# A mixture-of-experts stage interleaved with the last attention batch

**Trace summary.** How to read it: one execution, slowest core, us unless ns; L and a number is a source line. 1 busy time by engine, 2 the same in 40 slices (tenths; PEclk the granted TensorE clock), 3 DMA queues, 4 the chain that set the end, 5 groups by cost and what they waited for, 6 DMA issues and landing times. The chain is left out here.

```text
span 746.2 us, 13075 instructions
## 1 busy us (share of the span) xinstructions
PE 620.9 (83%) x3404; PEld 396.3 (53%) x3404; DVE 547.8 (73%) x1164; ACT 528.2 (71%) x1410; POOL 469.2 (63%) x489
## 2 busy tenths in 40 slices
PE   6599999999999999999995610199989999999295
PEld 4245454445454554455442310188888988889142
DVE  6979888888898788988898440377777877778036
ACT  5569989888999898889894220167766777676157
POOL 5045355977868868768686676027767666667482
PEclk9799999999999999999997755589999999999698
DMA  8533853356435643555346011313333323332197
GB/s 268 168 75 89 221 133 86 93 134 156 100 80 137 152 97 95 135 142 129 89 109 155 27 57 46 102 35 95 91 95 94 92 86 93 88 91 77 23 390 268
DMA packets 60402, 87.55 MB, mean 117 GB/s; under 512 B 9946, under 2 KB 30085, under 8 KB 60332
## 3 DMA queue, kind: packets, MB, share of 16 engines
q1 hardware_dynamic: 51100, 69.77, 34.8%
q0 software_dynamic: 8704, 16.93, 7.8%
q10 hardware_dynamic: 528, 0.02, 0.0%
HBM read 25.70 MB, written 24.29 MB: 67 GB/s over the span
## 5 line engine op out<-in xcount | busy, mean ns | idle before, releaser
L1228 POOL DMA_INDIRECT expert_results<-yw,G x144 | 142.9, 992 | 95.6 <-ACT yw L1202 49.1
L834 POOL TENSOR_TENSOR Sv<-Sv,qs 128x512 f32<-128x512 f32 x128 | 158.4, 1269 | 70.4 <-DVE Sv L413 64.7
L842 POOL DMA_INDIRECT routed_rows<-tr,slot x128 | 125.1, 977 | 59.3 <-issue 35.4
L413 DVE TENSOR_TENSOR_SCAN Sv<-bank,kv 128x512 f32<-128x512 f32 x128 | 146.1, 1205 | 1.5
L289 PE MATMUL bank<-Sv,red 128*128 128x512 f32 x256 | 130.9, 618 | 9.5 <-POOL Sv L834 8.9
L1076 PE MATMUL bank<-w,hid 128*128 x576 | 87.6, 289 | 0.0
L1186 ACT ACTIVATE thi<-bank,ns 128x256 f16<-128x256 f32 x72 | 34.1, 474 | 70.9 <-PE bank L1040 70.4
L1050 PE MATMUL bank<-thi,w1hi 128*128 128x256 f16 x288 | 79.7, 277 | 0.0
L1052 PE MATMUL bank<-tlo,w1hi 128*128 128x256 f16 x288 | 79.6, 276 | 0.0
L1051 PE MATMUL bank<-thi,w1lo 128*128 128x256 f16 x288 | 79.6, 276 | 0.0
L432 DVE TENSOR_TENSOR kv<-kv,bank 128x1024 f32<-128x1024 f32 x64 | 75.4, 1214 | 2.2 <-DMA kv<-vw 1.9
(11 more groups left out here) (209 smaller groups left out, 1268.3 us busy)
## 6 DMA issues: line engine op xcount, KB each, us to landing
kv<-vw SPq DMA_DIRECT2D x128, 256.0 KB, 5.0
G<-routed_rows SPq DMA_DIRECT2D x72, 130.0 KB, 2.2
Y<-expert_results SPq DMA_DIRECT2D x16, 512.0 KB, 10.3
tr<-tr SPq DMA_DIRECT2D x16, 256.0 KB, 2.6
out_dram<-X SPq DMA_DIRECT2D x16, 256.0 KB, 4.2
expert_results<-yw,G POOLq DMA_INDIRECT x144, 2.3
routed_rows<-pad SPq DMA_DIRECT2D x16, 130.0 KB, 2.8
w<-in_L_ffn_mlp_w_dram SPq DMA_DIRECT2D x1, 2048.0 KB, 17.0
```

Of the source, the lines that this page charges most:

```text
L413: dve.tensor_tensor_scan(Sv[:, v], B_D[:], kv[:, v], 0.0, ALU.mult, ALU.add).then_inc(s_scan, 1)
L834: pool.tensor_tensor(Sv[:, v], Sv[:, v], qs[:, b % 2], ALU.mult).then_inc(s_qS, 1)
L842: pool.indirect_dma_start(rows, bass.IndirectOffsetOnAxis(ap=slot[:, g % 2, h * C + c, k:k + 1], axis=0), tr[:, r, c, k, :], None).then_in ...
L1228: pool.indirect_dma_start(results, bass.IndirectOffsetOnAxis(ap=G[:, t % DEPTH, h, P + 1:W].bitcast(I32), axis=0), yw[:, t % RING, h], Non ...
```

**Starting point.**

| | before |
|---|---|
| median time of 3 executions | 748.2 us (747.92 to 749.67) |
| profiled execution, its own time | 747.88 us |
| its span in the profile | 746.2 us |
| TensorE busy | 620.9 us (83%) |
| VectorE busy | 547.8 us (73%) |
| ScalarE busy | 528.2 us (71%) |
| GpSimd busy | 469.2 us (63%) |

**Task.**

```python
x = x + _layernorm(attention(_layernorm(x)))        # x is 16 batches x 512 tokens x 128
x = x + _layernorm(ffn(_layernorm(x)))
# attention: projections, a causal 4-tap convolution, then a scan over the 512 tokens of each head:
#   S = S * exp(g_t) + k_t (outer) (v_t * beta_t);  o_t = q_t S     (16 heads of 8)
# ffn, with 8 experts of hidden size 256, each token goes to its top 2:
t = rms_norm(x) * norm_scale
top_v, top_i = top_k(t @ gate_w + gate_b, 2);  probs = softmax(top_v)
for each expert e:
    h = t @ w1[e] + b1[e]                            # 128 -> 512, even columns gate, odd linear
    glu, lin = minimum(h[::2], 7), clip(h[1::2], -7, 7)
    y = (glu * sigmoid(1.702 * glu) * (lin + 1)) @ w2[e] + b2[e]
    out += weight_of_e * y
out = x + out
```

**Modification.** There is no block boundary between attention and experts any more. The last attention step (`TAIL`, batch 15) is written out by hand, and the tile loop follows it directly on every engine. A first table is made from the counts of the first 12 batches: it names the 40 tiles that are surely full by then. Batches 12 and 13 are routed one step earlier, and batch 15's tokens, logits, top-2 choice, positions and slots are computed between the first tiles (steps 1 to 6 of the tile loop). A second table, made in steps 7 and 8, names the other 32 tiles. GpSimd sends batches 12 and 13, then the results of six tiles (`EARLY`), then batches 14 and 15, then the other results. The tile buffers lie in `w1` and `kv`; the normalised copy of X lies in `Sv` and `tr`. Up to tile 10 the second product has one bank.

```diff
+    SURE = NB - 4
+    FULL = (SURE * T * TOP - E * (Q - 1)) // Q          # 40
+            PARTS = ((0, FULL), (FULL, TILES))
+            EARLY = 6
+            ONE_BANK = 11
+            def bank_y(t):
+                return B_T if t >= ONE_BANK and t % 2 else B_W
...
 # TensorE
-                        after(pe, s_slot, (b - 1) // 2)
+                        after(pe, s_slot, (b - 1) // 2 if b < TAIL - 1 else NB // 2 - 1)   # project_out(b)
...
-                    for k in range(FIRST + 1, LAST + 1):
+                    for k in range(FIRST + 1, TAIL):
...
+                        if k == TAIL - 1:
+                            positions(NB // 2 - 2, e, B_W)
                         if valid(k):
                             project_out(k)
...
+                    reduce_all(TAIL, 0, 3)
+                    t_transposes(TAIL - 1)
+                    reduce_all(TAIL, 3, 6)
+                    logits(TAIL - 1, B_W)
+                    reduce_all(TAIL, 6, HD)
+                    norm_o(TAIL)
+                    biases(0)
+                    project_out(TAIL)
+                    for k in range(-1, TILES + 2):
...
+                        if k + 1 < TILES:
+                            transposes(k + 1)
+                        if 0 <= k < TILES:
+                            first_product(k)
+                        if k == 1:
+                            t_transposes(TAIL)
+                        if k >= 2:
+                            second_product(k - 2)
+                        if k == 2:
+                            logits(TAIL, B_T)
+                        if k == 5:
+                            positions(NB // 2 - 1, TAIL, B_T)
+                        if k == 10:
+                            biases(1)
...
 # VectorE
+                        if k == TAIL - 1:
+                            full_tiles()
+                            assign(NB // 2 - 2, B_W)
...
+                    for v in range(2, HD):
+                        scan(TAIL, v)
+                    take_logits(TAIL - 1, B_W)
+                    first_table()
+                    gate(TAIL)
+                    centre_experts()
+                    copy_biases(0)
+                    update(TAIL)
+                    dve.wait_ge(m["m_bias_s"], 1)
+                    for k in range(-1, TILES + 1):
...                                                # limit, rows_low, hidden, lift as before
+                        if k == 3:
+                            take_logits(TAIL, B_T)
+                            choose(NB // 2 - 1)
+                        if k == 4:
+                            mark(NB // 2 - 1)
+                        if k == 6:
+                            assign(NB // 2 - 1, B_T)
+                        if k == 7:
+                            dve.wait_ge(s_route, links)
+                            second_counts()
+                        if k == 8:
+                            second_table()
+                        if k == 11:
+                            copy_biases(1)
...
 # ScalarE
+                    second_norm(TAIL)
+                    rows_high(0)
+                    third_norm(TAIL)
+                    rows_high(1)
+                    third_deviations()
+                    tokens(TAIL)
+                    act.preload_act_table_set(GELU_SET)
+                    act.wait_ge(s_scan, HD * NB)
+                    act.wait_ge(m["m_bias_s"], 1)
+                    gated(0)
...                                                # rows_high, unit, weighted, gated as before
+                        if k == 4:
+                            act.preload_act_table_set(LOG_SET)
+                            shares(NB // 2 - 1)
+                            act.preload_act_table_set(GELU_SET)
...
 # GpSimd
-                    for k in range(FIRST + 2, LAST + 1):
+                    for k in range(FIRST + 2, TAIL):
...
+                    scatter(TAIL - 3)
+                    scatter(TAIL - 2, 0, 2)
+                    shift(TAIL)
+                    scatter(TAIL - 2, 2, C)
+                    for t in range(EARLY):
+                        send_results(t)
+                    scatter(TAIL - 1)
+                    scatter(TAIL)
+                    for t in range(EARLY, TILES):
+                        send_results(t)
...
 # SyncE
+                    copy_rows(TAIL - 1)
+                    sp.wait_ge(m["m_at"], 1)
+                    sp.wait_ge(s_w1l, E)
+                    for r in range(RT):
+                        sp.wait_ge(s_sent[r], 16 * C * TOP * (SURE // RT))
+                    for t in range(GROUP):
+                        load_rows(t)
+                    copy_rows(TAIL)
+                    for t in range(GROUP, 2 * GROUP):
+                        load_rows(t)
...                                                # the padding rows
+                    for t in range(2 * GROUP, FULL):
+                        load_rows(t)
+                    sp.wait_ge(m["m_at"], 2)
...
+                    for t in range(FULL, TILES):
+                        load_rows(t)
```

More of the change, by code:

```diff
@@ L214, in build_program, with place_in @@
             s_sent = [sem(f"s_sent{r}") for r in range(RT)]
-            s_w1, s_w2 = sem("s_w1"), sem("s_w2")
+            s_w1, s_w1l, s_w2 = sem("s_w1"), sem("s_w1l"), sem("s_w2")
+            tab = at("tab", [P, 2, TILES], I32)
+            pad_at = at("pad_at", [P, E], I32)
+            tiles_of, ends, taken, skip, split = (at(n, [P, E]) for n in ("tiles_of", "ends", "taken", "skip", "split"))
+            te, row, pick = (at(n, [P, TILES]) for n in ("te", "row", "pick"))
+            biasT = at("biasT", [P, 4, TILES])
+            thi, tlo = at("thi", [P, 2, Q], F16), at("tlo", [P, 2, Q], F16)
+            RING, GROUP, DEPTH = 4, 8, 8
+            def place_in(flat_tile, at_column, *dims):
+                n = math.prod(dims)
+                names = "abcd"[:len(dims)]
+                return flat_tile[:, at_column:at_column + n].rearrange(
+                    f"p ({' '.join(names)}) -> p {' '.join(names)}", **dict(zip(names, dims))), at_column + n
+            w1f, kvf = w1[:].rearrange("p e f -> p (e f)"), kv[:].rearrange("p v t -> p (v t)")
+            G, free = place_in(w1f, 0, DEPTH, 2, W)
+            yw, free = place_in(w1f, free, RING, 2, P)
+            over, free = place_in(w1f, free, E, SLOTS)
+            le, free = place_in(w1f, free, FULL, E)
+            assert free <= E * 512
+            glu, free = place_in(kvf, 0, 2, 2, Q)
+            lin, free = place_in(kvf, free, 2, 2, Q)
+            hid, free = place_in(kvf, free, 2, 2, Q)
+            m = sems("m_count m_tab m_exp m_pick m_at m_bias m_bias_s m_l3 m_rs3 m_sh3 "
+                     "m_pad m_T m_hi m_lo m_g m_l m_glu m_min m_u m_hid m_y m_yw")
+            m_in = [sem(f"m_in{q}") for q in range(DEPTH)]
+            m_out = [sem(f"m_out{q}") for q in range(RING)]
             w2sum = at("w2sum", [P, 2 * E])
@@ L402, in _, with reduce_all, transposes @@
                             conv_v(nn)
+                        if k == TAIL - 1:
+                            positions(NB // 2 - 2, e, B_W)
                         if valid(k):
                             project_out(k)
+                    def reduce_all(b, first, end):
+                        for v in range(first, end):
+                            reduce_v(b, v)
+                    experts = {}
+                    def transposes(t):
+                        pe.wait_ge(m_in[t % DEPTH], 16 * (t // DEPTH + 1))
+                        if t == 0:
+                            pe.wait_ge(s_th, NB)
+                        elif t == 1:
+                            pe.wait_ge(s_e1, NB)
+                        else:
+                            pe.wait_ge(m["m_lo"], t - 1)
+                        for h in range(2):
+                            last = pe.transpose(B_X[t % 2][:, h * P:(h + 1) * P], G[:, t % DEPTH, h, 0:P], ident[:])
+                        last.then_inc(m["m_T"], 1)
@@ new lines, in half @@
+                    def half(t, to, first, done):
+                        p, e = t % 2, experts[t]
+                        for c in range(2):
+                            cols = slice(first + c * P, first + (c + 1) * P)
+                            w_hi = w1hi[:, bass.ds(e, 1), cols].rearrange("p a f -> p (a f)")
+                            w_lo = w1lo[:, bass.ds(e, 1), cols].rearrange("p a f -> p (a f)")
+                            at = to[:, c * Q:(c + 1) * Q]
+                            pe.matmul(at, w_hi, thi[:, p], start=True, stop=False)
+                            pe.matmul(at, w_lo, thi[:, p], start=False, stop=False)
+                            last = pe.matmul(at, w_hi, tlo[:, p], start=False, stop=True)
+                        last.then_inc(done, 1)
@@ new lines, in second_product @@
+                    def second_product(t):
+                        p, e = t % 2, experts[t]
+                        if t == 0:
+                            pe.wait_ge(s_x1, NB)
```

(183 more changed lines are left out.)

356 lines of the change are left out of this document (141 added, 215 removed).

**Outcome.** Change in run time: -2.4%.

The changed kernel takes 730.94 us (median of 4, 730.33 to 731.64) against 748.93 us for the kernel before, measured beside it (median of 4). The ratio is 0.9759, with a 95% interval of 0.974 to 0.9779: 18 us faster, inside the forecast range, 10 us above the forecast of 721 us.

What follows compares the result with a forecast made beforehand. The prediction took a serial gap between attention and experts, not an engine, as the bound. First weighting 48 us earlier, part given back, sends ending about 673 us against 701.4, final stage unchanged: 748.2 - 27 = 721 us, range 710 to 732.

Steps and rivals of the forecast that it cites:

- The serial gap bounds the kernel there: Between attention and experts no engine binds: last output projection at 423 us, first tile transposed only at 482.7 us.
- The first weighting at 447 us: First weighting of a tile's results at 447 us against 495.4, 48 us earlier, with about 3.5 us delay from early routing.
- Routing on VectorE inside the tiles costs some 7 us: In tiles 3 to 8, some 12 us of routing and tables on VectorE puts the sixth result near 468 us, not 461.
- GpSimd's 16 row sends from 471 to 491 us stall the tiles behind tile 9: Sends of batches 14 and 15 hold GpSimd for 21 us, stalling tiles behind tile 9 with four result buffers.
- The eleventh weighting at 498 us: After the stall behind tile 9, the eleventh weighting of a tile's results starts near 498 us.
- With four result buffers: The forecast's reason why tiles stall behind tile 9 during GpSimd's 21 us of sends: only four result buffers.
- 61 more tiles at 2.79 us end at 668 us: After the eleventh weighting, 61 tiles at 2.79 us each end at 668 us against 693.2, 25 us earlier.
- Sends end 2 to 8 us later: Result sends end 2 to 8 us after the tiles' end at 668 us, at about 673 us against 701.4.
- The rival, a landing awaited by every tile at 3.6 us a tile: After the stall, sends never leave the ring; 72 times 0.8 us cost 58 us, ending near 753 us; slower: chance 0.03.
- GpSimd does not bound the changed kernel: GpSimd alone, 66 tiles of 2.58 us from 491 us, would end at 661 us, so it does not bound.

**Why the prediction was right, and which step of it missed.**

The main cause of the measured outcome is that the expert tiles start behind the last attention batch and no longer wait for all its rows to be sent: the first weighting of a tile's results comes at 445.7 us instead of 495.4, 49.7 us earlier. Of this 33.4 us are lost again before the last weighting, and the 16.3 us that are left are the difference of the two profiled spans (746.2 and 729.9 us). By the medians the kernel takes 730.9 us against 748.9, 18 us less.

- **The serial gap bounds the kernel there: right.** TensorE ran its last projection at 423 us and its first tile at 482.7 us before; after the change it idles 0.75 us between the two.
- **The first weighting at 447 us: right.** It was 445.7 us. It includes 4.1 us by which the last projection comes later, where 3.5 were forecast for the early routing of batches 12 and 13; no run took that routing away.
- **Routing on VectorE inside the tiles costs some 7 us: the size came out, the cause is open.** The forecast had the sixth result at 468 us instead of 461, and its weighting was at 466.7 us. Over tiles 0 to 9 the loss is 11.1 us. VectorE was busy 29.1 us in those ten steps instead of 19.9, as forecast in kind. But TensorE, which the forecast left out here, was busy 31.1 us instead of 24.0 and waited 2.9 us for the one bank that the second product had up to tile 10, and ScalarE loaded two function tables of 1.28 us each. This part was read from the two traces; no run took any of it away.
- **GpSimd's 16 row sends from 471 to 491 us stall the tiles behind tile 9: right.** They ran from 470.7 to 491.3 us, while those of batches 12 and 13 were over at 441.7 us, before the first result, as forecast. With eight more such sends the kernel took 740.5 us, 9.6 us more, and TensorE's idle time grew by 10.8 us: the pause grows as the sends do.
- **The eleventh weighting at 498 us: the number was right partly by luck.** It came at 498.7 us, but the wait that ended last was for rows and not for a result buffer. With twelve row buffers, where the wait was for a result buffer, the weighting came 3.7 us behind the first result send; from 491.3 us that makes 495.0 us, an estimate of what the forecast's own wait would have given here.
- **"With four result buffers": only half of it.** The same late sends also keep the row buffers, since a row buffer is free only when its tile's results have landed. TensorE's wait in the trace is for tile 14's rows. With twelve row buffers and still four result buffers the kernel took 713.7 us, and with eight result buffers as well 710.6 us: beside twelve row buffers the four result buffers are worth 3.2 us, and the eight row buffers more, 11.3 us by the difference to the run with eight row buffers and the padding written earlier (725.1 us). Eight result buffers with only eight row buffers were not run.
- **"61 more tiles at 2.79 us end at 668 us": this step failed.** From the eleventh weighting to the last it took 178.0 us, not 170. The missing term is SyncE's order: the padding blocks and their register reads stand between the loads of tiles 15 and 16, and after a stall the queue has no lead to hide them. TensorE idled 6.9 us for tile 16. With the padding written two loads earlier the kernel took 725.1 us, 5.9 us less, and the second pause was gone. The pace of the undisturbed tiles was as forecast, 164.3 us for the last 59, or 2.78 us each.
- **Sends end 2 to 8 us later: at its upper end.** They ended at 685.1 us, 8.4 us behind the last weighting at 676.6, as before the change (701.4 and 693.0). The forecast of 673 us took 5 us, the middle of that span, and missed 3 us here. With the 8 us of the failed step and 0.7 us at the eleventh weighting that makes up the 12 us between 673 and 685 us. The forecast of the time missed by 10 us and not by 12 because its sum took off 27 us, where its own figures, 701.4 and 673, give 28.4, and because the median lies 0.7 us below the profiled execution, from which these times are read.
- **The rival, a landing awaited by every tile at 3.6 us a tile:** it did not come. Tiles 12 to 71 run at the pace of before. Its price was added up wrongly: 58 us on top of 721 would be 779 us, and 0.8 us for each of the 61 tiles behind the stall 770 us, not 753. And GpSimd does not bound the changed kernel, as was said; with twelve row and eight result buffers its 148 sends fill 191 of 194.7 us, and that puts the end of the sends some 2.6 us later behind the last weighting.

The Trainium skill, "Perfetto Trace Analysis", section "DMA Instruction — SWDGE (GPSIMD)", says that the end of such an instruction in the profile is the end of making the descriptors and not of moving the data. This case's trace agrees: a send shows 0.98 us on GpSimd and its data lands 2.3 us after issue in the median, and the buffer is given back only then, with tile 14's load at 495.1 us behind a send at 492.6.

**What to carry to other kernels.**

When two stages are overlapped, work that filled a gap does not go away: put it on the timeline of the engine that does it, and ask which buffers it keeps from being freed. A run of 20 us on one engine is nearly free if the buffers around it hold 20 us of the other engines' work. If they hold less it costs the rest: here a run of 20.7 us idled TensorE for 13.3 us, and every further send cost its own length. All rings that the late event frees must be deep enough, the input ring as well as the output ring. One-off work on an issuing queue, such as padding and register reads, belongs where that queue waits anyway, since just after a stall it has no lead.

**What the runs showed of the hardware.**

In the pause of 13.3 us TensorE's granted clock fell to 0.50, the lower of its two levels, 1.2 GHz, and matmuls of 128x256 took 0.42 us instead of 0.27 for about 2.3 us behind each pause (497.66 to 499.98 us, then 511.35 to 513.65, there behind 6.9 us of idle time). Eleven matmuls that start 0.21 us apart instead of 0.11 make some 1.1 us a pause, an estimate from these rows; with the padding written earlier the two steps behind the first pause still took 6.4 us instead of 5.3. The Trainium skill, "TensorE: Matmul & The Clock Gate", section on the HAM clock gate, gives 1.2 GHz for the idle and 2.4 GHz for the busy state; the rows agree, with 0.50 in the pause and 1.00 in the undisturbed tiles. The window of 490 to 500 us had 0.50 in the changed kernel, 0.66 with deeper row buffers (TensorE idle for 7.7 us) and 1.00 with both deepened (2.4 us), so here a shorter pause also kept more of the clock.

With twelve row buffers and four result buffers the weightings of tiles 9 and 10 were still 13.2 us apart (16.9 in the changed kernel), while TensorE's idle time fell from 13.3 to 7.7 us, and 5 us more came back over the following 59 tiles. That had not been expected. A likely reason is that TensorE, then ahead of the sends, could hide its own breaks behind them; no run isolated this.
